# Dense mixture of experts with its matrix products as three float16 products in place of float32 ones

### What is the reference?

```python
def _L1_ffn_ref(x, w1, b1, w2, b2, centroids, w_route):
    ...
    logits = cos_scores + route_scores
    gates = _top_k_softmax(logits, TOP_K)
    h = jax.nn.gelu(jnp.einsum('bsd,edh->bseh', x, w1) + b1, approximate=False)
    expert_out = jnp.einsum('bseh,ehd->bsed', h, w2) + b2
    out = jnp.einsum('bse,bsed->bsd', gates, expert_out)
    return out
```

### What does the change do?

Ups and downs of the mixture become three float16 products each (high by high, low by high, high by low), with factors of scale taken out in the Gelu and in the final sum. The weight halves are made in four more units (of four pieces) during the recurrence, and loaded from DRAM in place of the float32 weights. ScalarE makes the high half of each tile's input and of each gated hidden block, VectorE the low halves. The downs follow the ups by two products across the tile boundaries, the final sum of a tile is made within the next tile, and the preparation of later tiles is laid out anew; rows of the tile after next are loaded before the gates are stored. The weights of the last block are loaded after the mixture.

```diff
-        v1 = WA[:, 0:2048].rearrange("p (e k f) -> p e k f", e=E, k=KD)
-        v2 = WA[:, 2048:4096].rearrange("p (e d) -> p e d", e=E)
+        v1_pair, v2_pair = (WA[:, i * 2048:(i + 1) * 2048].bitcast(F16).rearrange("p (u n c) -> p u n c", u=2, n=2) for i in range(2))
+        mix_pair = WB[:, 0:2048].bitcast(F16).rearrange("p (f n c) -> p f n c", f=RING, n=2)
+        HT_pair = WB[:, 2048:4096].bitcast(F16).rearrange("p (i n k c) -> p i n k c", i=2, n=2, k=KD)
...
-        UNITS = E * 4 + 12
+        FIRST_DENSE = E * 4 + 12
+        UNITS = FIRST_DENSE + 4
+        SIDE_UNITS = ((UNITS + 1) // 2, UNITS // 2)
...
+                if u >= FIRST_DENSE:
+                    h, half = (u - FIRST_DENSE) // 2, (u - FIRST_DENSE) % 2
+                    if h == 0:
+                        return t["L1_ffn_w1"].rearrange("e (k p) f -> p e k f", p=P)[:, half * 4:half * 4 + 4]
+                    return t["L1_ffn_w2"].rearrange("e p d -> p e d")[:, half * 4:half * 4 + 4]
...
-            sp.dma_start(v1, t["L1_ffn_w1"].rearrange("e (k p) f -> p e k f", p=P)).then_inc(w1_loaded, 16)
-            sp.dma_start(v2, t["L1_ffn_w2"].rearrange("e p d -> p e d")).then_inc(w1_loaded, 16)
+            for i, pair in enumerate((v1_pair, v2_pair)):
+                sp.dma_start(pair, dense_parts[0 + 2 * i:2 + 2 * i].rearrange("u p n c -> p u n c")).then_inc(w1_loaded, 16)
...
+                if j + 2 < NTILE:
+
+                    sp.wait_ge(crow_psum, NTILE + j + 1)
+                    load_pair(1, j + 2)
                 store_gates(j)
                 load_gates(j)
-                if j + 2 < NTILE:
-
-                    sp.wait_ge(crow_psum, NTILE + j + 1)
-                    load_pair(1, j + 2)
...
-            def mixture_hidden(j, f):
-                hidden(ffn[2], f % RING, j * E + f, ACT.Gelu, v1b[:, f:f + 1], "act_hid")
+            def mixture_hidden(c):
+
+                act.wait_ge(ffn[2]["up_psum"], c + 1)
+                act.wait_ge(ffn[2]["hid_ready"], c + 1)
+                nc.scalar.activation(hid[:, c % RING], banks[c % RING][:], ACT.Gelu, bias=v1b[:, c % E:c % E + 1], scale=1.0 / ASCALE
+                                     ).then_inc(ffn[2]["act_hid"], 1)
+
+            def mixture_high(c):
+
+                act.wait_ge(dense_gated, GATED2 + c + 1)
+                act.wait_ge(ffn[2]["hid_used"], c + 1)
+                nc.scalar.mul(mix_pair[:, c % RING, 0], hid[:, c % RING], XSCALE).then_inc(dense_high, 1)
+
+            def input_high(j):
+
+                act.wait_ge(x_added, NTILE + j + 1)
+                if j >= 2:
+                    act.wait_ge(ffn[2]["up_psum"], (j - 1) * E)
+                nc.scalar.mul(HT_pair[:, j % 2, 0], HT[:, :, cols(j)], XSCALE).then_inc(wide_high, 1)
             square(0)
+            input_high(0)
             logits_copy(0)
             norm_sqrt(0)
             gate_exp(0)
             gates_copy(0)
             for f in range(RING):
-                mixture_hidden(0, f)
+                mixture_hidden(f)
             square(1)
+            input_high(1)
             logits_copy(1)
             norm_sqrt(1)
+            for c in range(RING - 1):
+                mixture_high(c)
             gate_exp(1)
             for j in range(NTILE):
                 for f in range(E):
-                    if j or f >= RING:
-                        mixture_hidden(j, f)
-                    if f == (1 if j else 5) and j + 1 < NTILE:
+                    c = j * E + f
+                    if c >= RING:
+                        mixture_high(c - 1)
+                        mixture_hidden(c)
+                    if f == 1 and 2 <= j + 1 < NTILE:
+                        gate_exp(j + 1)
+                    if f == 4 and j + 1 < NTILE:
                         gates_copy(j + 1)
+                    if f == 2 and j and j + 1 < NTILE:
+                        input_high(j + 1)
                     if j + 2 < NTILE:
                         if f == 3:
                             square(j + 2)
...
                             logits_copy(j + 2)
                         if f == 7:
                             norm_sqrt(j + 2)
-                            gate_exp(j + 2)
+            mixture_high(NTILE * E - 1)
...
+            def input_low(j):
+                dve.wait_ge(wide_high, WIDE2 + j + 1)
+                V.scalar_tensor_tensor(HT_pair[:, j % 2, 1], HT[:, :, cols(j)], XSCALE, HT_pair[:, j % 2, 0], ALU.mult, ALU.subtract
+                                       ).then_inc(wide_ready, 1)
...
-            def mixture_tile(j):
-
-                ahead = j + 2 < NTILE
-                if ahead:
-                    sum_pair(1, j + 2)
-                dve.wait_ge(g_loaded[j % 2], j // 2 * 32 + 32)
-                for f in range(E):
-                    dve.wait_ge(S["act_hid"], j * E + f + 1)
-                    V.tensor_tensor(hid[:, f % RING], hid[:, f % RING], g1[:, j % 2, f], ALU.mult).then_inc(S["hid_ready"], 1)
-                    if j:
-                        conv_tap(j - 1, f)
-                    if j == 0 and f == RING - 1:
-                        choose2(1)
-                        gates(1)
-                    if ahead:
-                        if f == 2:
-                            add_turned(1, j + 2)
-                        if f == 6:
-                            scores(j + 2)
-                        if f == 7:
-                            choose2(j + 2)
-                            gates(j + 2)
+            def gate_hidden(c):
+                if c % E == 0:
+                    dve.wait_ge(g_loaded[c // E % 2], c // E // 2 * 32 + 32)
+                dve.wait_ge(S["act_hid"], c + 1)
+                V.tensor_tensor(hid[:, c % RING], hid[:, c % RING], g1[:, c // E % 2, c % E], ALU.mult).then_inc(dense_gated, 1)
+
+            def mixture_low(c):
+                dve.wait_ge(dense_high, DENSE2 + c + 1)
+                V.scalar_tensor_tensor(mix_pair[:, c % RING, 1], hid[:, c % RING], XSCALE, mix_pair[:, c % RING, 0], ALU.mult, ALU.subtract
+                                       ).then_inc(S["hid_ready"], 1)
+
+            def mixture_out(j):
                 dve.wait_ge(S["hid_used"], (j + 1) * E + RING)
                 for m in range(KD):
                     x_t = XT[:, m, cols(j)]
-                    ins = V.tensor_tensor(x_t, x_t, banks[4 + m][:], ALU.add)
+                    ins = V.scalar_tensor_tensor(x_t, banks[4 + m][:], 1.0 / ASCALE, x_t, ALU.mult, ALU.add)
                 ins.then_inc(S["out_free"], 1)
                 dve.wait_ge(S["out_free"], j + 2)
                 dve.sem_inc(S["out_done"], 1)
+            def mixture_tile(j):
+
+                for f in range(E):
+                    gate_hidden(j * E + f)
+                    if f == 0 and j:
+                        mixture_out(j - 1)
+                    if j:
+                        conv_tap(j - 1, f)
+                    mixture_low(j * E + f)
+                    if f == 1 and 2 <= j + 1 < NTILE:
+                        gates(j + 1)
+                    if j == 0 and f == RING - 2:
+                        choose2(1)
+                        gates(1)
+                    if f == 2 and j + 2 < NTILE:
+                        add_turned(1, j + 2)
+                    if f == 3 and j and j + 1 < NTILE:
+                        input_low(j + 1)
+                    if f == 5 and j + 3 < NTILE:
+                        sum_pair(1, j + 3)
+                    if f == 6 and j + 2 < NTILE:
+                        scores(j + 2)
+                    if f == 7 and j + 2 < NTILE:
+                        choose2(j + 2)
+
             dve.wait_ge(w2s_loaded, 11 * 16)
+            sum_pair(1, 2)
             for j in range(NTILE):
                 mixture_tile(j)
+            mixture_out(NTILE - 1)
...
-            def mixture_up(j, f):
-
-                pe.wait_ge(S["hid_ready"], j * E + f + 1)
+            def mixture_up(c):
+                j, f = c // E, c % E
+                if f == 0:
+                    pe.wait_ge(wide_ready, WIDE2 + j + 1)
+
+                if c >= RING:
+                    pe.wait_ge(S["act_hid"], c - RING + 1)
                 for k in range(KD):
-                    last = nc.tensor.matmul(banks[f % RING][:], v1[:, f, k], HT[:, k, cols(j)], start=k == 0, stop=k == KD - 1)
+                    for w, x in PARTS:
+                        last = nc.tensor.matmul(banks[c % RING][:], v1_pair[:, f // 4, w, f % 4 * KD * P + k * P:f % 4 * KD * P + (k + 1) * P],
+                                                HT_pair[:, j % 2, x, k], start=k + w + x == 0, stop=(k, x) == (KD - 1, 1))
                 last.then_inc(S["up_psum"], 1)
+
+            def mixture_down(c):
+                j, h = c // E, c % E
+                if h == 0:
+
+                    pe.wait_ge(S["out_free"], j + 1)
+                    pe.wait_ge(g_loaded[j % 2], j // 2 * 32 + 32)
+                    for m in range(KD):
```

(107 more changed lines are left out.)

2 lines of the change are left out of this document (removed).

### What does the profiler show before the change?

The page is one execution under the profiler, slowest core; times in us unless marked ns, Lnnn a source line. Parts: engine busy times, 40 slices in busy tenths (PEclk is TensorE's granted clock), DMA queues, the critical chain, the costliest instruction groups (busy, mean ns, idle before and its releaser), DMA issues.

```text
span 2742.9 us, 78813 instructions
## 1 busy us (share of the span) xinstructions
PE 2517.0 (92%) x29710; PEld 1932.6 (70%) x29711; DVE 1665.9 (61%) x8061; ACT 1061.2 (39%) x3350; POOL 416.7 (15%) x481
## 2 busy tenths in 40 slices
PE   6999999999999999988999998999987999999887
PEld 5777777777777777777999996555772333378476
DVE  4666666666666666665555554666663666662565
ACT  2223333333333332225666664111553233343555
POOL 1001000000000000001111111322550000000444
PEclk9999999999999999999999998999997999999999
DMA  9925454221112230006777776321544431000024
GB/s 301 347 91 204 167 180 171 72 72 63 62 58 71 72 116 29 10 11 216 256 257 253 252 256 226 104 72 57 152 142 146 147 115 63 0 0 0 30 79 141
DMA packets 176587, 347.07 MB, mean 127 GB/s; under 512 B 33784, under 2 KB 105056, under 8 KB 164384
## 3 DMA queue, kind: packets, MB, share of 16 engines
q1 hardware_dynamic: 157024, 292.37, 32.1%
q0 software_dynamic: 17344, 48.78, 4.9%
q10 hardware_dynamic: 1920, 1.84, 0.2%
HBM read 192.80 MB, written 150.14 MB: 125 GB/s over the span
## 4 chain that ended last, share of the span: by engine, by line
PE 76%; DVE 13%; ACT 5%; issue 4%; DMA 2%; POOL 1%; SPq 0%; ACTq 0%; POOLq 0%; DVEq 0%
PE bank L1884 19%; PE bank L2059 8%; PE bank L2070 7%; PE bank L1871 7%; PE bank L2165 4%; DVE rhpart L1291 3%; PE bank L2294 3%; PE bank L2338 3%; PE bank L2410 3%; ACT bank L834 2%; PE bank L2219 2%; PE bank L2174 2%; PE bank L2233 2%; PE bank L2387 2%; DVE h_high L1306 2%
## 5 line engine op out<-in xcount | busy, mean ns | idle before, releaser
L1884 PE MATMUL bank<-h_high,WB 128*128 128x8 f16 x9216 | 417.9, 169 | 30.9 <-DVE h_high L1306 23.6
L1884 PEld LDWEIGHTS bank<-h_high,WB 128*128 128x128 f16 x9216 | 341.3, 106 | 115.6 <-DVE h_high L1306 93.9
L1884 PE MATMUL bank<-rhpart,WB 128*128 128x8 f16 x6144 | 285.9, 171 | 76.8 <-DVE rhpart L1291 6.3
L1884 PEld LDWEIGHTS bank<-rhpart,WB 128*128 128x128 f16 x6144 | 241.9, 106 | 120.8 <-DVE rhpart L1291 120.1
L1884 PE MATMUL bank<-h_low,WB 128*128 128x8 f16 x4608 | 296.7, 170 | 0.0
L1871 PE MATMUL bank<-XT,WB 128*128 128x128 f32 x768 | 295.3, 481 | 0.0
L2059 PE MATMUL bank<-WA,WB 128*128 128x256 f16 x1872 | 256.5, 274 | 3.3 <-DMA b_up<-b_cols 3.3
L2070 PE MATMUL bank<-WB,hid 128*128 128x256 f16 x1872 | 254.9, 273 | 0.0
L1407 DVE SCALAR_TENSOR_TENSOR hid<-WA,hid 128x256 f16<-128x256 f32 x312 | 132.0, 423 | 188.2 <-ACT hid L894 188.2
L834 ACT ACTIVATE bank<-bank 128x16 f32<-128x16 f32 x512 | 86.0, 168 | 405.2 <-PE bank L1884 405.2
L1306 DVE TENSOR_TENSOR_SCAN h_high<-mix_times,bank 128x32 f16<-128x32 f32 x512 | 113.1, 221 | 199.8 <-ACT bank L840 199.8
(11 more groups left out here) (375 smaller groups left out, 4383.2 us busy)
## 6 DMA issues: line engine op xcount, KB each, us to landing
WB<-w_parts SPq DMA_DIRECT2D x80, 1024.0 KB, 5.3
tile_rows<-WA SPq DMA_DIRECT2D x32, 2176.0 KB, 12.2
WA<-tile_rows SPq DMA_DIRECT2D x78, 272.0 KB
w_parts<-WB SPq DMA_DIRECT2D x36, 512.0 KB, 3.3
WB<-in_L_ffn_w SPq DMA_DIRECT2D x32, 512.0 KB, 5.0
GB<-gates SPq DMA_DIRECT2D x8, 2048.0 KB
WA<-expert_rows SPq DMA_DIRECT2D x16, 512.0 KB, 5.7
WB<-expert_rows SPq DMA_DIRECT2D x16, 512.0 KB, 8.1
```

The source lines that it names most:

```text
L1884: last = nc.tensor.matmul(bank[:, m * width + s * B:m * width + (s + 1) * B], wpart[:, g, w, k, m * P:(m + 1) * P], part[a][:, k * B:(k + ...
```

### How fast was the old version?

| | before |
|---|---|
| time, median of 3 (us) | 2746.72 (2746.08 to 2748.8) |
| profiled execution, its own time (us) | 2744.74 |
| its span (us) | 2742.9 |
| TensorE matmuls busy | 2517.0 us, 92% |
| VectorE busy | 1665.9 us, 61% |
| ScalarE busy | 1061.2 us, 39% |
| chain that ended last | TensorE 76%, VectorE 13%, ScalarE 5%, issue 4% |
| down products of the mixture, on TensorE | 122.3 us, 256 records |
| up products of the mixture, on TensorE | 119.7 us, 256 records |
| granted TensorE clock, mean | 0.979 |

### Did it help?

Change in run time: -0.8%.

| | before | after |
|---|---|---|
| time, median (us) | 2746.59 (2746.08 to 2748.8, 4 runs) | 2726.26 (2720.21 to 2726.71, 4 runs) |
| ratio | | 0.992, 95% interval 0.9907 to 0.9932 |
| span of the profiled execution (us) | 2742.9 | 2724.6 |
| TensorE busy | 2517.0 us, 92% | 2483.3 us, 91% |
| VectorE busy | 1665.9 us, 61% | 1718.6 us, 63% |

The kernel is 20.3 us faster, and the forecast was 46. Nearly all of the gain is made between the first bias sum of the mixture (2096.83 us before, 2096.64 after) and the end of its last sum (2374.4 before, 2354.3 after). By stretches between the bias sums of neighbouring tiles: the first takes 36.9 us in place of 39.4, the next five 174.8 in place of 182.8 (35.0 each), the last two to the end 46.0 in place of 55.4.

A forecast was written before the change was run, and what follows sets the result against it. TensorE was taken to bound the mixture, the bound then passing to VectorE, about level with it; savings of 25, 8, 11 and 3 us, 47 in all, less about 1, gave 2701 us, range 2684 to 2722.

The forecast's parts named there:

- 29.5 us of TensorE: Full mixture tile: TensorE's need once 30.0 us of float32 matmuls give way to 96 float16 ones, 22.5 us in all.
- 30.3 us of VectorE: Full mixture tile: VectorE's 23.2 us of work plus 5.7 for eight low halves and about 1.4 for the input's.
- my 0.235: Mixture matmuls: one float16 pass costs at most 0.235 us, if a float32 record of 0.469 us is two passes.
- That allowance of 1.7 us for waiting: Full mixture tiles: uneven extra work on TensorE and VectorE lifts the 30.3 us of VectorE to about 32 us.
- where I said 25: Five full mixture tiles: about 5 us saved in each, 25 us together.
- where I said 8: First mixture tile: it has no convolution taps and saves about 8 us.
- where I said 11: Last two mixture tiles: less preparation, so they save about 11 us together.
- The strongest rival on my list: Mixture downs: serial handoffs make an expert 5.0 us, not 4.6, adding about 3 us a tile, about 2771 us; held unlikely.
- 3 for the gain and 1 for the loss: Mixture start: earlier row load gains perhaps 3 us; recurrence: sixteen extra weight pieces lose about 1 us.

### Why was the prediction wrong: the size of the gain in the full tiles?

Right was the direction (faster, given 0.93), and what bounds the stage once it is well ordered. I worked out 29.5 us of TensorE and 30.3 us of VectorE a tile in place of 36.96. VectorE measured 28.7 us of work. I had added up whole lengths, but VectorE's operations overlap in the profile: a low half of 0.69 us began at 2210.10 us and the next operation at 2210.71. For TensorE, 29.5 us a tile is what it measured when the convolution taps were cut short and the waits removed, but that agreement is luck: at full clock its work was 27.9 us (a float16 matmul took 0.217 us, not my 0.235), and stretches at half clock, which my sum did not have, filled the rest. With the waits removed and all work done, a tile took 30.5 us.

Wrong was the step from there to the time: "with uneven extra work on both I expect about 32 us a tile". That allowance of 1.7 us for waiting was a guess over volumes. The kernel as changed took 35.0 us, so five full tiles saved 8.0 us where I said 25. The first saved 2.5 where I said 8, with a wait of 6.3 us. Of the 5.5 us missing there, 3.1 came back when two operations were moved as told below (33.8 us in place of 36.9); a wait of 3.4 us for the gates of the second tile stayed. The last two, which prepare no further tile, saved 9.4 where I said 11.

The main cause of the outcome is one wait that the new order makes. Of the gain that the three float16 products offer, the turn of the next tile's gates on TensorE took back most: it stands behind the up product of the fourth expert, and it needs VectorE to have emptied the PSUM bank, which VectorE does behind the low half of the third expert. That low half needs an up product, a Gelu, a gate product and a high half first. TensorE stood 21.1 us in all, up to 6.3 at a time, and behind the wait its matmuls ran at half speed (2.77 us for six, against 1.46), which cost a further 1.25 us in the tile with the wait of 4.28 us. VectorE in turn waited 35.9 us in all for Gelus, behind products that TensorE could not issue; with the order mended at both ends it was 10.9. The evidence is in the order alone: with VectorE's add two experts earlier the kernel took 2702.2 us, with TensorE's gate turn one product later 2699.4, with both 2695.4, with the add one expert later 2735.0, all with the same operations. So the change was good for some 50 us in a better order, and its own order took back some 30 of them. Full tiles took 30.6, 30.7, 30.5 and 37.6 us.

The strongest rival on my list was that the handoffs in series hold TensorE at each down. It was near but aimed at the wrong place. The downs were not what waited, since they trail by two products; it was a small operation on the path of the next tile's gates that met the same chain of handoffs with one down and one up product of slack. I had read the diff's reordering of the gates' preparation and priced only the volumes in it. The change had moved the turn from the first to the fourth expert and made it wait for an add of the tile after next; the question "which operation in TensorE's order needs something late in VectorE's order?" would have found it.

Volume of VectorE was not what made most of the loss: with the convolution taps cut to 16 columns, which leaves VectorE a third idle, the kernel as ordered still took 2711.5 us with waits of up to 3.3 us at the same place; with the order mended as well it took 2688.2. With the order mended, volume binds only about the last 1.0 us a tile. One thing stays open: also with the waits gone, TensorE's clock was at half for a stretch behind the bias sum of most tiles, which costs up to 1.7 us a tile (29.9 against 28.2 us, with the taps cut), and no run was made to find its cause. Nor was half a change safe: float16 ups alone, which add no pass over the hidden block, gave 2718.7 us, faster than the whole; float16 downs alone 2732.3.

Two small terms, 3.6 and 3.8 us, cancelled. The mixture began 3.6 us later, by the last store of expert rows (2058.6 against 2055.0 us). Some 2 us of it was there at the end of the recurrence, where the added weight pieces fall, but runs of the same recurrence ended anywhere from equal to 2 us later, so I can't say how much the pieces cost; the rest arose in expert stages whose code was not changed, and stays open. The loads of the mixture's first rows and gates then gave as much back, where I had said 3 for the gain and 1 for the loss.

### What carries over to other kernels?

When a change takes time off the bounding engine, don't add a flat allowance to the larger of two volumes: walk the bounding engine's new order once, and for each operation ask how late in the other engine's order its input stands, counted in products of slack. Small operations that share a PSUM bank with the preparation of a later tile are the ones to look at. Here VectorE idled a fifth of its time in a stage that ought to be level, and that was a sign of order and not of load; moving one operation by one place is a small edit and tells the two apart.

### What did the runs show of the hardware?

- A wait of TensorE cost more than itself. After 4.28 us of idling the granted clock was 0.50 and six float16 matmuls of 512 columns took 2.77 us; at 1.00 again they took 1.46 us. The same matmuls of one tile kept TensorE busy for 29.57 us with the wait removed, 30.82 us in the kernel after, and 32.15 us with VectorE's add one expert later.
- The clock also fell without a long wait. With the waits removed by the two moves TensorE idled 0.93 us before the bias sum and nowhere else in the tile, and some 2 to 6 us behind its start the granted clock was 0.59. With the convolution taps cut as well, three of four tiles had such a dip and took 29.93 us, and one had none and took 28.24 us, though the idling was 0.36 us before both kinds.
- A tensor-tensor operation of GpSimd (128x1024 float32, 2.4 us) held up a VectorE operation on 128x4 float32 that began 0.2 us after it: 2.32 us in place of 0.17. Four such sums each held up one operation of VectorE, to 2.3 to 2.7 us. The Trainium skill, SBUF — State Buffer, section Who interferes with whom, says that the two engines share a pair of ports which the one that comes first keeps for its whole instruction; by that rule, the trace agrees: the VectorE operation ended with GpSimd's.
- A float16 product with 512 columns in a steady stretch took 0.217 us a matmul (products of six issued 1.30 us apart, at 2222.54 and 2223.84 us), less than the bound of 0.235 us that the forecast used.
